# Layer normalisation of a four-layer graph network: the squares move to the scalar engine in two halves, relu and scale become one vector operation

### What is the reference?

```python
def _layernorm(x, axis=-1, eps=1e-05):
    m = jnp.mean(x, axis=axis, keepdims=True)
    v = jnp.var(x, axis=axis, keepdims=True)
    return (x - m) / jnp.sqrt(v + eps)

h = jnp.maximum(_layernorm(x, axis=-1), 0.0)
x = x + _L0_gnn_ref(h, edge_index, edge_attr_32, ...)   # edge MLP, segment max
h = jnp.maximum(_layernorm(x, axis=-1), 0.0)
x = x + _L1_gnn_ref(h, src, dst, ...)                   # graph convolution
h = jnp.maximum(_layernorm(x, axis=-1), 0.0)
x = x + _L2_gnn_ref(h, edge_index, edge_attr_32, ...)   # meta layer with batch norms
h = jnp.maximum(_layernorm(x, axis=-1), 0.0)
x = x + _L3_gnn_ref(h, edge_weight, edge_attr_3, edge_index, ...)  # tensor-product convolution
```

### Which lines change?

VectorE subtracts the mean in two halves of 49 chunks. ScalarE squares each half as soon as it is there, and VectorE sums each half's squares once ScalarE has them. The scaling by the reciprocal deviation and the relu, two VectorE operations before, are one `scalar_tensor_tensor` that takes the maximum with zero first and multiplies then.

```diff
             step_done, var_ready, std_ready = sem("ln_step"), sem("var_ready"), sem("std_ready")
+            centred, squares = sem("centred"), sem("centred_squared")
+            halves_of = [slice(0, NB // 2), slice(NB // 2, NB)]
             with nc.Block() as block:
                 @block.vector
                 def _(v):
                     step = Chain(v, step_done)
                     step(v.tensor_reduce(r1, x_nm[:], AX_X, ALU.add))
                     step(v.tensor_scalar(r1, r1, 1.0 / D, None, ALU.mult))
-                    step(v.tensor_tensor(d, x_nm[:], spread(r1), ALU.subtract))
-                    step(v.tensor_tensor(sq, d, d, ALU.mult))
-                    step(v.tensor_reduce(r2, sq, AX_X, ALU.add))
+                    for c in halves_of:
+                        v.tensor_tensor(d[:, c, :], x_nm[:, c, :], r1[:, c].unsqueeze(2).broadcast_to([P, NB // 2, D]),
+                                        ALU.subtract).then_inc(centred, 1)
+                    for n, c in enumerate(halves_of):
+                        v.wait_ge(squares, n + 1)
+                        step(v.tensor_reduce(r2[:, c], sq[:, c, :], AX_X, ALU.add))
                     v.tensor_scalar(r2, r2, 1.0 / D, EPS, ALU.mult, ALU.add).then_inc(var_ready, 1)
                     v.wait_ge(std_ready, 1)
                     step(v.reciprocal(r2, r1))
-                    step(v.tensor_tensor(d, d, spread(r2), ALU.mult))
-                    step(v.tensor_scalar(h_nm[:], d, 0.0, None, ALU.max))
+                    v.wait_ge(centred, 2)
+                    step(v.scalar_tensor_tensor(out=h_nm[:], in0=d, scalar=0.0, in1=spread(r2), op0=ALU.max, op1=ALU.mult))
 
                 @block.scalar
                 def _(a):
+                    for n, c in enumerate(halves_of):
+                        a.wait_ge(centred, n + 1)
+                        a.activation(sq[:, c, :], d[:, c, :], ACT.Square).then_inc(squares, 1)
                     a.wait_ge(var_ready, 1)
                     a.activation(r1, r2, ACT.Sqrt).then_inc(std_ready, 1)
```

### What did one profiled run look like?

The page is one execution under the profiler, slowest core; times in us unless marked ns, Lnnn a source line. Parts: engine busy times, 40 slices in busy tenths (PEclk is TensorE's granted clock), DMA queues, the critical chain, the costliest instruction groups (busy, mean ns, idle before and its releaser), DMA issues. The chain is left out here.

```text
span 9096.4 us, 196182 instructions
## 1 busy us (share of the span) xinstructions
PE 8062.2 (89%) x46133; PEld 3889.5 (43%) x46133; DVE 6618.1 (73%) x15484; ACT 3363.3 (37%) x11116; POOL 5936.0 (65%) x6036
## 2 busy tenths in 40 slices
PE   5888888887599999995999999978859999999998
PEld 2333333333244444444444444446624444444444
DVE  6666666666566666664555555568879999999998
ACT  1222222222000000000111111124439999999998
POOL 4777777777577777772777777730007777777675
PEclk8889988899799999996999999989979999999999
DMA  4233232322322222222333333333302111111112
GB/s 99 67 67 67 67 66 67 67 67 64 29 42 42 42 41 41 42 42 19 70 76 77 74 76 77 75 82 99 100 10 41 37 37 37 37 37 37 37 37 37
DMA packets 687684, 506.54 MB, mean 56 GB/s; under 512 B 378044, under 2 KB 531453, under 8 KB 687486
## 3 DMA queue, kind: packets, MB, share of 16 engines
q1 hardware_dynamic: 464574, 404.33, 17.3%
q0 software_dynamic: 192512, 99.64, 9.7%
q10 hardware_dynamic: 30528, 1.74, 0.2%
HBM read 436.92 MB, written 68.10 MB: 56 GB/s over the span
## 5 line engine op out<-in xcount | busy, mean ns | idle before, releaser
L1846 POOL DMA_INDIRECT rows<-h_table,idx x1664 | 1572.0, 945 | 673.1 <-issue 519.6
L509 POOL DMA_INDIRECT rows<-h_table,idx x1664 | 1643.7, 988 | 536.5 <-issue 494.4
L948 POOL DMA_INDIRECT rows<-h_table,idx x1344 | 1357.2, 1010 | 468.9 <-issue 367.3
L1323 POOL DMA_INDIRECT rows<-h_table,idx x1344 | 1282.6, 954 | 469.5 <-issue 391.6
L1339 PE MATMUL banks<-big 128*128 128x512 bf16 x6300 | 1405.4, 380 | 18.5 <-DVE big L1450 18.5
L970 PE MATMUL banks<-big 128*128 128x512 bf16 x6300 | 1408.8, 381 | 0.0
L1908 PE MATMUL banks<-w2m,hid 128*128 128x384 f32 x3328 | 1189.5, 501 | 49.9 <-ACT hid L1857 46.1
L1869 ACT ACTIVATE f_r<-rows,by_edge 128x24 f32<-128x24 f32 x4992 | 1073.2, 313 | 63.2 <-DVE f_d L1975 53.8
L1339 PEld LDWEIGHTS banks<-big 128*128 128x128 bf16 x6300 | 603.8, 98 | 745.8 <-issue 55.5
L970 PEld LDWEIGHTS banks<-big 128*128 128x128 bf16 x6300 | 604.8, 99 | 704.5 <-issue 8.1
L802 DVE TENSOR_TENSOR_SCAN run<-keep,run,banks 32x512 f32<-32x512 f32 x415 | 525.5, 1266 | 504.0 <-PE banks L717 503.9
(11 more groups left out here) (259 smaller groups left out, 11525.1 us busy)
## 6 DMA issues: line engine op xcount, KB each, us to landing
rows<-h_table,idx POOLq DMA_INDIRECT x6016, 2.4
dst_b<-in_dst_row SPq DMA_DIRECT2D x416, 128.0 KB
z<-z_dram SPq DMA_DIRECT2D x416, 128.0 KB, 2.6
dist<-in_dist SPq DMA_DIRECT2D x416, 128.0 KB
feat<-in_eaT SPq DMA_DIRECT2D x752, 64.0 KB
z_dram<-z SPq DMA_DIRECT2D x336, 128.0 KB, 2.3
keep<-keep_dram SPq DMA_DIRECT2D x416, 64.0 KB
by_edge<-in_eaT SPq DMA_DIRECT2D x416, 64.0 KB
```

The lines of the kernel that those rows point to most:

```text
L509: pool.indirect_dma_start(out=rows_of(u, j), out_offset=None, in_=table, in_offset=bass.IndirectOffsetOnAxis(ap=idx[:, u // 2, (u % 2) * T ...
L948: pool.indirect_dma_start(out=rows[:, u, j, :], out_offset=None, in_=h1_table, in_offset=bass.IndirectOffsetOnAxis(ap=idx[:, u // 2, (u % ...
L1323: pool.indirect_dma_start(out=rows[:, u // 2, j, u % 2, :], out_offset=None, in_=h_table, in_offset=bass.IndirectOffsetOnAxis(ap=idx[:, u ...
L1846: pool.indirect_dma_start(out=rows[:, u, j, :], out_offset=None, in_=h_table, in_offset=bass.IndirectOffsetOnAxis(ap=idx[:, u // 2, (u % 2 ...
```

### What were the times without the change?

| | before |
|---|---|
| time, median of 3 | 9099.04 us (9097.11 to 9101.51) |
| the profiled execution, its own time | 9098.57 us |
| its span | 9096.4 us |
| VectorE (DVE) busy | 6618.1 us (73%) |
| ScalarE (ACT) busy | 3363.3 us (37%) |
| GpSimd (POOL) busy | 5936.0 us (65%) |
| TensorE (PE) busy | 8062.2 us (89%) |
| table loads of ScalarE | 1, of 1.28 us, at 48.9 us |

### What was predicted before the run?

VectorE alone was taken to bound the kernel where the change acts. Three calls at 4.9 us and one at 1.8 us sum to 16.5 us, giving 9082.5 us; predicted 9082 us, range 9077 to 9088 us.

### What happened to the run time?

The kernel needs nearly the same time, 0.25% less.

| | before | after |
|---|---|---|
| time, median of 20 | 9101.15 us (9094.36 to 9105.47) | 9078.34 us (9062.9 to 9088.64) |
| ratio | | 0.9975, 95% interval 0.9968 to 0.9982 |
| the profiled execution, its own time and span | 9098.57, 9096.4 us | 9067.6, 9065.8 us |

The change takes 22.8 us off, 0.25% (by the interval 16 to 29 us).

The account below looks back on a forecast made before the run.

Parts of the forecast that it names:

- Relu and scale in one operation: In each normalisation call, VectorE's scale and relu, 3.42 and 1.79 us, become one operation of 3.42 us, saving 1.8 us.
- The squares moved to ScalarE: In each normalisation call but the second, a VectorE pass of 3.43 us goes, at the cost of two instructions: near 3.1 us saved.
- the cost of splitting: In the normalisation block, halving the subtraction and the sum adds two VectorE instructions, estimated at 0.16 us fixed each.
- Call 2: Second normalisation call: small tensor_scalar held to the second memset's end, so squares save nothing; otherwise 3.1 us more, 9079.4 us.
- The same wait at the mean: In the second call, the 98-element tensor_scalar L391 took 7.23 us and ended with GpSimd's first memset.
- The sum, 16.5 us: Over the four normalisation calls, 3 x 4.9 + 1.8 = 16.5 us saved, giving 9082.5 us, 0.18% less.
- The loss feared from tables of ScalarE: Square and square root pull ScalarE's tables back and forth, ending near 9105 us; slower by over 0.2% had chance 0.04.
- The long loops are untouched: Outside the normalisation blocks, the long loops stay as they are, so time leaving VectorE's chain leaves the end time.
- strongest way to the other side: ScalarE table switching, or long loops in another phase against transfers, loses over 16.5 us: near 9105 us; slower by 0.2%: 0.04.

### Why was the prediction right, and what it left out?

The main cause of the 22.8 us is time taken out of the four normalisation blocks, in which VectorE's chain of steps sets the time and the rest of the kernel waits: 17.3 us by the two traces (104.15 to 86.89 us). Putting the two parts in alone gave 7.3 and 10.0 us there, which add up. Putting 17.7 us of useless VectorE work back into the blocks gave 9105.3 us against 9098.6 us before, beside it; but 11.2 us of that are a longer last loop, for a cause of its own (below), so this run does not show that the blocks are the whole of the gain.

- **Relu and scale in one operation, forecast at 1.8 us a call: right.** It took 3.43 us in place of 3.42 and 1.79 us and gave 1.82 us in each call.
- **The squares moved to ScalarE, forecast at 3.1 us a call: right in mechanism, 0.2 us too small.** The term that was mis-sized is the cost of splitting: forecast 0.32 us, measured 0.13 us. The chain from the first subtraction to the variance fell from 10.38 to 7.05 us, 3.33 us less. The prediction charged 0.16 us in full for each of two more instructions, 0.32 us. From start to start the subtraction took 3.46 us whole and 3.41 us in halves, the second half starting some 0.08 us before the first ends and the first sum as much before the second ends, and the sum 3.46 us whole and 3.64 us in halves: 0.13 us for both. The Square of half the data was bounded at 1.9 us and took 1.51 us, beneath VectorE's work.
- **Call 2 gives nothing for the squares, since the small tensor_scalar waits out GpSimd's second memset: right.** It took 3.61 us, to 0.07 us after the memset's end (0.21 us in the other calls), and the call fell by 1.82 us only. With the two memsets of 64 partitions made one of 128, the operation took 0.21 us and the call 3.4 us less. The trace bears out what the Trainium skill has on "SBUF — State Buffer", section "Who interferes with whom": a `tensor_scalar` can take the port pair that VectorE shares with GpSimd and is then blocked until the other's instruction ends, a `tensor_tensor` meets only GpSimd's reads, and a `tensor_reduce` never contends. Here two half subtractions took 3.49 us and the sums 3.60 us while the memset ran, the same as without one, and the `tensor_scalar` of 98 elements took 7.22 us, against 0.21 us in the call that has no memset.
- **The same wait at the mean, seen by the prediction in call 2 and untouched by the change.** The small `tensor_scalar` that divides the sums by 32 is held by the first memset in calls 2, 3 and 4: 7.22, 7.23 and 7.53 us where call 1 has 0.21 us. Together these waits are 21.3 us, more than the change took out of the blocks; so in these calls VectorE's steps did not follow each other with nothing between, as the prediction had it. No run moved these memsets elsewhere, so what that would give is not shown.
- **The sum, 16.5 us: the blocks gave 17.3 us; the kernel gave 22.8 us.** With the interval of 16 to 29 us the blocks alone can be the whole. The prediction's 9082 us was set against a before of 9099 us, and 9078.34 us lies in its range; but it held a change of less than 0.2% to be likelier, and the measured one is 0.25%, 0.18% to 0.32%.
- **The 5 to 6 us between the blocks' gain and the median stay open.** In the two profiled executions the stage between calls 1 and 2 is 9.2 us shorter after the change and that between calls 3 and 4 is 5.7 us shorter, at a granted clock of 0.87 against 0.86 and 0.96 against 0.96 of full speed. But the sum of the first three stages ranged from 6646.9 to 6666.4 us in eight profiled executions of eight kernels with the same work in them, and no run here tells chance from an effect of the code's place there. The two kernels whose last loop lies eight instructions later (the change, and the change with one memset in call 2) have the two shortest sums, 6646.9 and 6653.6 us, which would fit either.
- **The loss feared from tables of ScalarE: no.** There are two loads of 1.28 us where there was one, the second while ScalarE had nothing to do; none came back in later calls.
- **"The long loops are untouched": true of this change, by luck, and not of its parts.** The prediction named a loss in the long loops as its strongest way to the other side, by their phase against the transfers. What the runs showed is another mechanism and a real danger: once in each iteration of the last loop VectorE's control instructions pause for about 0.12 us, at a place that depends on how many instructions lie ahead of the loop, and where VectorE has nothing queued the pause is lost. Relu and scale alone made the last loop 11.6 us longer, more than the 7.3 us that they saved, and the kernel no faster (9102.11 us against 9098.6 us). Four memsets of one element, which move the last loop's VectorE code back to its old place, returned the loop to 2281.2 us. Seven such memsets added to the whole change made the loop 2295.5 us and left 6.2 of the gain's 22.8 us (against 9108.17 us of the kernel before beside it, interval from 14 us faster to 3 us slower). The whole change moves that code by eight instructions, and there the pause stays hidden: 2281.8 us against 2280.9 us.

### What carries over to other kernels?

Between barriers, where one engine works alone, every microsecond taken from its chain comes off the end; count the chain instruction by instruction, and look at what it will meet earlier than before: a small `tensor_scalar` that arrives while GpSimd clears memory waits until that instruction ends. Look for such a wait in the kernel before, too: here three of them cost more than the edit saved. When an edit of a few microseconds gives nothing or the wrong sign, compare the stages that it didn't touch: a loop in which one engine is the bottleneck can become 0.5% longer because instructions were added or taken away far ahead of it. Try a few dummy instructions before the edit is judged.

### What did the runs show of the hardware?

- In six of the eight kernels VectorE's control instructions pause for about 0.12 us once in each iteration of the last loop, at a place that moves when instructions are added ahead of the loop. Where VectorE has work queued it costs nothing; where not, it cost 0.10 to 0.12 us in an iteration of 21.4 us, and the last loop was 11 to 15 us longer. It is no DMA that fetches instructions anew in each iteration: no packet of the instruction queues starts between 6882 and 9066 us with relu and scale alone, nor between 6889 and 9062 us in the kernel before. What else makes the pause, no run here shows.
- A `tensor_scalar` of 98 elements that meets a memset of GpSimd waits to its end (7.2 us, 3.6 us), but gets in between two memsets that follow each other: after the change it ended at 2296.82 us, 0.07 us after the first memset, and the second started 0.04 us after the first and took its full 10.65 us.
- A memset of GpSimd over 12672 f32 elements took 10.65 to 10.66 us for 32, 64 or 128 partitions alike.
